# Latent attention: four of sixteen maximum-score chunks of a unit computed among the value products two units earlier

**Trace summary.** The page is one execution under the profiler, slowest core; times in us unless marked ns, Lnnn a source line. Parts: engine busy times, 40 slices in busy tenths (PEclk is TensorE's granted clock), DMA queues, the critical chain, the costliest instruction groups (busy, mean ns, idle before and its releaser), DMA issues. The chain is left out here.

```text
span 1619.1 us, 21955 instructions
## 1 busy us (share of the span) xinstructions
PE 1401.4 (87%) x7364; PEld 1011.1 (62%) x7364; DVE 923.9 (57%) x1684; ACT 692.1 (43%) x1310; POOL 898.1 (55%) x623
## 2 busy tenths in 40 slices
PE   6699999999999999877659999976733479999998
PEld 6466666666666666562337888842521258888886
DVE  4666777776776776328942333348689843333333
ACT  1466666665666665302223333323313033333332
POOL 3198888887888887606304454536204124554543
PEclk8699999999999999987969999988966579999999
DMA  8000000000000000000011111100000011111111
GB/s 249 11 11 11 11 11 12 11 12 13 11 11 11 11 11 0 1 26 0 1 35 46 57 46 56 45 23 0 1 27 0 10 38 57 57 45 57 49 53 38
DMA packets 39832, 47.70 MB, mean 29 GB/s; under 512 B 27808, under 2 KB 30112, under 8 KB 39328
## 3 DMA queue, kind: packets, MB, share of 16 engines
q1 hardware_dynamic: 39744, 46.57, 9.7%
HBM read 45.51 MB, written 1.05 MB: 29 GB/s over the span
## 5 line engine op out<-in xcount | busy, mean ns | idle before, releaser
L706 DVE TENSOR_REDUCE la_nm<-la_psS 128x1 f32<-128x400 f32 (+1 forms) x512 | 282.1, 573 | 77.8 <-PE la_psS L465 54.9
L644 ACT ACTIVATE la_PT<-la_psE 128x512 f32<-128x512 f32 x384 | 228.7, 600 | 203.1 <-PE la_psE L489 187.6
L1215 POOL TENSOR_TENSOR f_hlo<-f_h,f_hhi 128x512 fp32r<-128x512 f32 x116 | 149.8, 1291 | 282.2 <-ACT f_hhi L1360 282.2
L1415 DVE TENSOR_TENSOR f_t<-f_a,f_psU 128x512 f32<-128x512 f32 x116 | 79.9, 689 | 339.4 <-PE f_psU L1246 326.3
L537 POOL TENSOR_TENSOR la_PS<-la_PS,la_PT 128x1536 f32<-128x1536 f32 x64 | 221.4, 3460 | 7.1
L465 PE MATMUL la_psS<-la_KThi,la_Q 128*128 128x400 f32 (+1 forms) x512 | 190.4, 386 | 8.2 <-DVE la_Q L698 4.2
L1360 ACT ACTIVATE f_hhi<-f_h 128x512 fp32r<-128x512 f32 x116 | 73.3, 632 | 267.1 <-DVE f_h L1420 253.1
L488 PE MATMUL la_psE<-la_Q,la_KThi 128*128 128x512 f32 (+1 forms) x416 | 169.2, 407 | 4.0 <-issue 3.3
L501 PE MATMUL la_psV<-la_PT,KV 128*64 128x256 f32 x1536 | 171.2, 379 | 0.0
L533 POOL TENSOR_TENSOR la_PS<-la_PT 128x1536 f32<-128x1536 f32 x32 | 111.9, 3497 | 103.5 <-ACT la_PT L644 86.9
L489 PE MATMUL la_psE<-la_Qm,la_KTlo 128*128 128x512 f32 (+1 forms) x416 | 165.8, 399 | 0.0
(11 more groups left out here) (311 smaller groups left out, 2728.8 us busy)
## 6 DMA issues: line engine op xcount, KB each, us to landing
f_Wraw<-in_f_stream SPq DMA_DIRECT2D x58, 448.0 KB, 3.3
raw<-in_ctx SPq DMA_DIRECT2D x16, 384.0 KB
lw_wq<-in_wq SPq DMA_DIRECT2D x1, 2048.0 KB, 18.3
lw_wo<-in_woT SPq DMA_DIRECT2D x1, 2048.0 KB, 22.1
lw_wkcq<-in_wkcqT SPq DMA_DIRECT2D x1, 1536.0 KB, 12.9
X<-in_x SPq DMA_DIRECT2D x2, 512.0 KB, 4.7
out<-X SPq DMA_DIRECT2D x8, 128.0 KB, 1.8
lw_wqr<-in_wqrT SPq DMA_DIRECT2D x1, 768.0 KB, 8.2
```

Source lines behind the costliest of these rows:

```text
L644: act.activation(weights_of(qt, kt), psE[kt % 3][0:rows(kt), :], ACT.Exp).then_inc(s_ex, 1)
L706: dve.tensor_reduce(nm[:, k, c:c + 1], psS[c % 2][:, 0:min(b, KEYS) - a], AX.X, ALU.max).then_inc(s_mx, 1)
L1215: pool.tensor_tensor(hlo[blk][:, :], h[blk][:, :], hhi[blk][:, :].bitcast(F32), ALU.subtract).then_inc(s_hlo, 1)
L1415: dve.tensor_tensor(t[:, :], a[blk][:, :], psU[:, :], ALU.mult).then_inc(s_t, 1)
```

**Timings so far.**

| | before |
|---|---|
| time, median of 3 | 1619.39 us (1619.11 to 1619.6) |
| profiled execution | 1620.87 us, its span 1619.1 us |
| busy over the span: TensorE, VectorE, ScalarE, GpSimd | 87%, 57%, 43%, 55% |
| busy from 200 to 300 us, all latent attention | 99.11, 72.64, 64.08, 89.38 us of 100 |
| granted TensorE clock from 200 to 300 us | 1.00 |
| maxima (line 706) | 512 of 573 ns, 282.1 us |
| exponentials (line 644) | 384 of 600 ns, 228.7 us |

**Reference program.**

```python
for b in range(16):                  # batches
    kv = rope(ctx[b])                # 1601 x 64, keys and values of all heads
    for h in range(16):              # heads; 64 queries of 64 numbers each
        s = q[b, h] @ kv.T           # 64 x 1601
        p = exp(s - s.max(-1))
        context[b, h] = (p / p.sum(-1)) @ kv
```

**Change tried.** Chunks 0 to 3 of unit u+2 are issued within the value products of unit u: two after tile 3 and two after tile 8, each pair behind a wait for the round that writes their keys or queries. The first part of unit u then holds the remaining 12 chunks of unit u+1, one after each of the first 12 exponent tiles. VectorE's order for a unit becomes: 12 maxima, first round, two maxima, second round, two maxima, quotient. Before the first unit the four chunks of unit 1 are issued on their own.

```diff
-        CHUNKS_AFTER = (2, 1, 1, 2, 1, 1, 2, 1, 1, 2, 1, 1, 0)
+        AHEAD = {3: (0, 1), 8: (2, 3)}
...
-        def values(pe, u, qt):
+        def values(pe, u, qt, ahead):
...
                     last = pe.matmul(psV[qt % 2][64 * k:64 * k + 64, 0:QP], KV[qt // 2 % 4][0:n, kt, :],
                                      weights_of(qt, kt)[:, k * QP:(k + 1) * QP], start=(kt == 0), stop=(kt == KT - 1))
+                if ahead and kt in AHEAD:
+                    pe.wait_ge(s_mlo, rounds_before(u) + (1 if kt == 3 else 2) if ahead == 1 else LAST_ROUND)
+                    for c in AHEAD[kt]:
+                        scores(pe, u + 2, (qt + 2) % QB, 0, c)
...
+                    ahead = 0 if last and qt >= QB - 2 else 1 if rounds_of(qt, last) else 2
                     for kt in range(KT):
                         exponents(pe, u, qt, kt)
                         if kt == 0 and more:
                             pe.wait_ge(s_mlo, rounds_before(u))
-                        for _ in range(CHUNKS_AFTER[kt] if more else 0):
-                            scores(pe, u + 1, nxt, chunk // 4, chunk % 4)
-                            chunk += 1
+                        if more and kt < 12:
+                            scores(pe, u + 1, nxt, kt // 4 + 1, kt % 4)
...
-                maxima(0)
+                maxima(0, 0, 16)
...
+                maxima(1, 0, 4)
...
                         if not (last and qt == QB - 1):
-                            maxima(u + 1)
+                            maxima(u + 1, 4, 16)
                         todo = rounds_of(qt, last)
+                        ahead = not (last and qt >= QB - 2)
                         if todo:
                             misc(R0 + 2 * u, *todo[0], psM)
+                        if ahead:
+                            maxima(u + 2, 0, 2)
+                        if todo:
+                            misc(R0 + 2 * u + 1, *todo[1], psE[2])
+                        if ahead:
+                            maxima(u + 2, 2, 4)
                         if not (isinstance(u, int) and u == 0):
                             quotient(u - 1, qt - 1, i * BODY + (qt - 1) // 2)
-                        if todo:
-                            misc(R0 + 2 * u + 1, *todo[1], psE[2])
```

More of the change, by code:

```diff
@@ L568, in _ @@
                 shift_rows(pe, 0)
+                for c in range(4):
+                    scores(pe, 1, 1, 0, c)
                 def step(i, qt, last):
@@ L576, in step @@
                     first = isinstance(u, int) and u == 0
-                    chunk = 0
+                    ahead = 0 if last and qt >= QB - 2 else 1 if rounds_of(qt, last) else 2
                     for kt in range(KT):
@@ L596, in step @@
                         sum_spread(pe, u - 1, qt - 1)
-                    values(pe, u, qt)
+                    values(pe, u, qt, ahead)
                 for qt in range(QB):
@@ L700, in misc, with maxima @@
                         last.then_inc(s_mlo, 1)
[L702 to L707, removed]
+                def maxima(u, c0, c1):
+                    for n in range(c0, c1):
+                        k, c = n // 4, n % 4
+                        a, b = CH[c]
+                        dve.wait_ge(s_sc, 16 * u + n + 1)
+                        dve.tensor_reduce(nm[:, k, c:c + 1], psS[c % 2][:, 0:min(b, KEYS) - a], AX.X,
+                                          ALU.max).then_inc(s_mx, 1)
+                    if c1 < 16:
+                        return
                     dve.wait_ge(s_mx, 16 * u + 16)
```

**Effect.** Run time went up by 0.52%.

The changed kernel took 1625.59 us (median of 7 runs, 1623.58 to 1631.72) against 1619.11 us for the kernel before (median of 7, 1612.16 to 1619.6): a ratio of 1.0052, with a 95% interval of 1.0031 to 1.0073. It is slower by about half a per cent.

A forecast was written before the change was run, and what follows sets the result against it. VectorE's maxima pace a unit's first part, TensorE its value products, where VectorE's order would now hold TensorE up. Saving 1.0 to 1.2 us against 1.4 us lost costs 6 to 13 us over 32 units: 1629 us, range 1608 to 1640.

The forecast's parts named there:

- The wait for the first key round: Value products of a unit with key rounds: TensorE, done with four value tiles, waits about 0.8 us for the first round's subtraction.
- The late quotient: End of VectorE's list: the 2.6 us quotient comes last, leaving VectorE free about 2.2 us after the value products, not before.
- The length of the value products: Second part of a unit, 5.72 us before: ends some 1.8 us later with key rounds, about 1.0 us longer with query rounds.
- The saving in the first part: Four maxima, 2.4 us, leave the first part; it then lasts 9.4 us or a little more, 1.0 to 1.2 us saved.
- The sum: Saving against a mean of 1.4 us lost: 0.2 to 0.4 us lost a unit, over 32 units 6 to 13 us.
- The other side: Late quotient hidden, first part loses its full 2.4 us against 1.4 us: 1587 us, half of it 1603; chance of faster 0.27.

**Why the prediction was right, and which of its terms were mis-sized.**

The main cause of the measured outcome: the change takes no work off either of the two engines that share the pace, and the hand-overs that it adds, points where one engine waits for the other, cost more than the shorter first part saves. In units with key rounds (key units) VectorE's chain from its first subtraction to the end of the maxima sets the pace; it now idles a second time, 0.80 us for the second pair of chunks, and took 16.13 us instead of 15.42. Seen from TensorE, over two neighbouring units the first parts fell by 3.0 us (from about 10.5 to 9.0 us each), and the value products grew by 3.7 us (from 5.72 to 7.17 us in a unit with query rounds, a query unit, and to 7.98 us in a key unit). From one unit's shift transposes to the next, query units came out even, 18.43 us against 18.44; key units went from 19.58 to 20.31 us, and 15 of them lost 11.1 us. Of that 4 us came back, at the start of the stage, in the query units of the first and last loop copies, and at a loop boundary. The measured loss is 0.52% (0.31 to 0.73%), 1625.59 us.

Point by point:

- **The wait for the first key round.** The prediction had TensorE wait 0.8 us for VectorE's subtraction in key units: 0.77 us was measured. It counted this wait as lost. With the pairs of key units put two tiles later the wait was gone and the step from one unit's shift transposes to the next stayed at 20.32 us; a wait of its size appeared at the start of the next first part (1.7 us of such waits in 200 us became 7.0). With the quotient's reciprocals left out, so that VectorE had room, the same edit took the step from 19.82 to 18.99 us. So the wait shows where TensorE stands while VectorE's chain paces the key unit.
- **The late quotient.** Predicted was that VectorE is free about 2.2 us after the end of the value products; it was 1.6 us (444.55 against 442.94). Counted from the start of the value products of a key unit, VectorE was free after 9.59 us, where the prediction's terms add up to 5.72 + 1.8 + 2.2 = 9.72: VectorE's chain was forecast rightly, and the value products took up more of it. That the late quotient holds TensorE up was right: leaving the reciprocals out shortened the steps in the middle of the stage by 0.45 to 0.5 us, and took the kernel to 1609.99 us.
- **The length of the value products: mis-sized.** Four chunks at their rate of columns (0.7 us) and the waits for VectorE's subtractions made 1.8 us in a key unit and 1.0 us in a query unit; 2.26 and 1.45 us were measured. What was missing is a price for interrupting: the four chunks' own 4 x 0.18 us leave 0.73 us in a query unit, where there is next to no wait, so 0.36 us for each pair. With the reciprocals left out and the four chunks issued singly, two more interruptions cost 0.68 us in a key unit, 0.34 each, and the kernel took 1636.17 us instead of 1609.99.
- **The saving in the first part: mis-sized the other way.** Predicted 1.0 to 1.2 us of the 2.4 us of maxima; 1.45 to 1.5 us came. The reason that it is not 2.4 was right in part, the late quotient; the rest is TensorE's own work: with the reciprocals left out, thirteen tiles and twelve chunks still take it 8.56 us.
- **The sum.** The two errors had opposite signs and nearly cancelled, and not by luck alone: both lengths are measured to the same point, where VectorE is free, and that point was forecast within 0.15 us in either kind of unit. By the prediction's terms a key unit loses 0.6 to 0.8 us and a query unit gains 0 to 0.2; measured were 0.65 to 0.75 us lost (1.23 in the first key unit) and from 0.23 gained to 0.05 lost. Over all units 6 to 13 us were forecast; 7.1 us in the stage were measured. The prediction had no term for the first step of the stage and the loop boundary, which gave 2.6 us back, so the closeness of the total is in part luck.
- **The other side.** The strongest way to a faster kernel was that the late quotient is hidden. It was not. Where it was made short, the time fell below that of the kernel before, but that kernel leaves the division out, and the kernel before was not run without it; so it is not shown that the move would pay with a hidden quotient.

One rival has to be named: putting the quotient last in the kernel before, with nothing else moved, cost 0.35% (0.16 to 0.53%) by itself, since VectorE then idles 1.12 us for ScalarE's copy instead of filling that time; in a key unit that was 0.50 us, of the 0.73 us that the whole change costs there. But within the changed kernel the quotient in its old place took 1696.45 us, because TensorE then stands up to 2.6 us before its second pair of chunks. Of the two places that were run, the order of VectorE's list is therefore not a fault beside the move but part of its price; other places were not run.

**What to carry to other kernels.**

When two engines in turn set the pace, moving work to where one of them seems idle pays only by the waits that go; list each engine's work as a chain from one hand-over to the next, and count the hand-overs that the move adds. A wait that goes and turns up elsewhere at the same length, with the period unchanged, tells which engine paces; making that engine's chain shorter and repeating the edit tests it. Work put into a run of matmuls of another shape cost more than its columns here: keep such interruptions few, and price them from a place in the trace where the shape changes already.

**What the runs showed of the hardware.**

The price of an interruption on TensorE, 0.33 to 0.36 us beside the columns, was not expected. A part of it was there to be seen before, where each unit goes back from the 64-column weights of the value products to 128 columns: the weight load of the first exponent tile stands idle 0.39 us.

The loop boundary near 380 us behaved differently. The windows of the kernel before around it (stretch, length, busy time and count of TensorE, its weight loads, VectorE, ScalarE and GpSimd, then granted clock, DMA share, GB/s):

```profile
376.00:380.00 4.00, 1.08 (x4) 0.67 (x4) 1.06 (x2) 0.60 (x1) 1.79 (x3) 1.00 0.21 50
380.00:384.00 4.00, 3.80 (x11) 3.18 (x12) 1.15 (x3) 1.53 (x3) 0.00 (x0) 0.57 0.26 59
```

and of the kernel after:

```profile
380.00:384.00 4.00, 1.82 (x17) 1.01 (x14) 2.89 (x6) 0.00 (x0) 3.04 (x5) 1.00 0.02 4
384.00:388.00 4.00, 2.72 (x13) 2.02 (x13) 1.54 (x3) 1.82 (x4) 0.00 (x0) 1.00 0.51 111
```

Before, TensorE worked 1.08 us of the four, and in the next stretch its mean granted clock was 0.57, most of it at the lower of the two levels, 1.2 GHz. After, it worked 1.82 and 2.72 us of two such stretches, and the clock stayed at 2.4 GHz; the step across this boundary was 21.78 us instead of 23.35. That is 1.57 us in the change's favour, but the move does not bring it about every time. At this boundary, in the profiles of the other kernels with moved chunks, the clock stayed at 1.00 in two (step 21.52 us with later pairs, 20.89 with single chunks and no reciprocals) and fell in three: to 0.62 over four us with the reciprocals left out (step 21.39), to 0.60 with the pairs later as well (21.67), to 0.50 with the quotient back in its place (24.49). With the order of the quotient alone changed, and no chunk moved, it fell to 0.50 (24.23). Since 21.39 us was reached with a fallen clock, the 1.57 us are not shown to be the clock's.
